# Rounding the second layer's activations on GpSimd instead of VectorE, with every engine's order rewritten

### Which function is being tuned?

```python
def attention(x, latents):             # called with x = ctx, latents = layernorm(x)
    xn, ln = layernorm(x) * gm + bm, layernorm(latents) * gl + bl
    q = ln @ Wq                        # 8 heads of 64
    k, v = split(concat([xn, ln], axis=-2) @ Wkv)
    return softmax((q / scale) @ k.T) @ v @ Wout

def act_quant(x):
    scale = 127.0 / clip(max(abs(x), axis=-1), 1e-05)
    return clip(round(x * scale), -128, 127) / scale

def ffn(x):                            # 512 -> 2048 -> 512
    h = act_quant(x) @ weight_quant(w1).T
    h = silu(depthwise_conv1d(h, conv_w, conv_b))           # 3 taps along the sequence
    return act_quant(h) @ weight_quant(w2).T

x = x + tanh(g_xattn) * attention(ctx, layernorm(x))
x = x + tanh(g_ffn) * ffn(layernorm(x))
```

### What does the change do?

The function that rounds one quarter goes from VectorE to GpSimd, with the same operation, tiles and waits, and stands in GpSimd's list behind the scaling of the quarters 0 and 1, and of 2 and 3. The lists of all five engines and the table of PSUM uses are reordered; the number of banks, the tiles and all other pieces of work stay. Some of the reordering only moves the point at which an iteration is cut. The set-up pieces are moved as well. The diff, cut to its core:

```diff
@@ the table of PSUM uses @@
+            ("amax", 0, 4, sig.am2_ready, 1, 1), ("k", 2, 1, sig.k_lo, DT, 3), ("s2", 0, 4, sig.sc2_ready, 1, 1),
+            ("v", 1, 1, sig.v_lo, KT, 2), ("ctxT", 0, 0, sig.zT_ready, 8, 2), ("q", 0, 1, sig.q_lo, 2, 1),
+            ("d1", 0, 3, sig.dq1_ready, 1, 1), ("v", 2, 1, sig.v_lo, KT, 3), ("ctxT", 1, 0, sig.zT_ready, 8, 4),
...
@@ SyncE, start of its list @@
                 if at(t, 0):
                     load_projection(0)
                 if at(t, 0):
-                    constants()
+                    load_projection(2)
                 if at(t, 0):
-                    load_projection(2)
+                    load_projection(1)
...
                 if live(t, 0):
                     load_ctx(t)
                 if at(t, 0):
-                    load_projection(1)
...
+                    constants()
@@ TensorE, part of its list @@
-                if live(t, 4):
-                    f2(t - 4, 0, 0)
...
+                if live(t, 3):
+                    f1(t - 3, 5)
+                if live(t, 4):
+                    f2(t - 4, 0, 0)
+                    f2(t - 4, 0, 1)
+                if live(t, 2):
+                    pv(t - 2, 3, par)
+                if live(t, 1):
+                    sim(t - 1, 3)
...
+                if live(t, 3):
+                    f1(t - 3, 6)
+                if live(t, 4):
+                    f2(t - 4, 0, 2)
+                    f2(t - 4, 0, 3)
+                if live(t, 3):
+                    f1(t - 3, 7)
                 if live(t, 4):
                     f2(t - 4, 1, 0)
...
@@ ScalarE, the set-up pieces @@
                 if at(t, 0):
-                    projection_hi(0)
-                if at(t, 0):
                     load_w1b()
                 if at(t, 0):
-                    projection_hi(1)
...
+                    projection_hi(0)
...
                 if live(t, 1):
                     ctx_norm(t - 1)
                 if at(t, 1):
-                    projection_hi(2)
...
+                    projection_hi(1)
@@ VectorE @@
-            def second_quant(b, i):
-                if i == 0 and due(TT * b):
-                    dve.wait_ge(sig.f2_psum, TT * b)
-                dve.wait_ge(sig.h_scaled, 4 * b + i + 1)
-                nc.vector.tensor_scalar(hq[:, 2 * i:2 * i + 2, :, :], z[:, 2 * i:2 * i + 2, :, :], MAGIC, MAGIC, ALU.add, ALU.subtract) \
-                    .then_inc(sig.hq_ready, 1)
...
             def iteration(t, par):
...
+                if live(t, 0):
+                    ctx_moments(t)
                 if at(t, 0):
                     constants()
+                if at(t, 1):
+                    projection_lo(2)
...
@@ GpSimd @@
+            def second_quant(b, i):
+                if i == 0 and due(TT * b):
+                    pool.wait_ge(sig.f2_psum, TT * b)
+                pool.wait_ge(sig.h_scaled, 4 * b + i + 1)
+                nc.gpsimd.tensor_scalar(hq[:, 2 * i:2 * i + 2, :, :], z[:, 2 * i:2 * i + 2, :, :], MAGIC, MAGIC, ALU.add, ALU.subtract) \
+                    .then_inc(sig.hq_ready, 1)
...
             def iteration(t, par):
+                if live(t, 5):
+                    hidden_scaled(t - 5, 3)
+                if live(t, 4):
+                    middle_tap(t - 4, 1)
+                if live(t, 1):
+                    kv_lo(t - 1, 0)
+                    kv_lo(t - 1, 1)
+                if live(t, 5):
+                    second_quant(t - 5, 2)
+                if live(t, 4):
+                    middle_tap(t - 4, 3)
+                if live(t, 5):
+                    second_quant(t - 5, 3)
...
                 if live(t, 4):
-                    hidden_scaled(t - 4, 0)
                     hidden_scaled(t - 4, 1)
...
+                    second_quant(t - 4, 0)
+                    second_quant(t - 4, 1)
                 if live(t, 0):
                     x_deviation(t)
...
+                if live(t, 2):
+                    probs_lo_pool(t - 2, 6)
+                if live(t, 4):
+                    hidden_scaled(t - 4, 2)
```

More of the change, by code:

```diff
@@ L422, in iteration @@
                 if at(t, 0):
-                    constants()
+                    load_projection(2)
                 if at(t, 0):
-                    load_projection(2)
+                    load_projection(1)
+                if live(t, 3):
+                    transpose_hi(t - 3, 4)
+                    transpose_lo(t - 3, 4)
+                if live(t, 4):
+                    quant_transpose(t - 4)
+                if live(t, 3):
+                    transpose_hi(t - 3, 5)
+                    transpose_lo(t - 3, 5)
+                    transpose_hi(t - 3, 6)
+                    transpose_lo(t - 3, 6)
+                    transpose_hi(t - 3, 7)
+                    transpose_lo(t - 3, 7)
+                if live(t, 2):
+                    transpose_hi(t - 2, 0)
                 if live(t, 0):
@@ L648, in iteration @@
             def iteration(t, par):
+                if live(t, 4):
+                    amax(t - 4)
+                if live(t, 1):
+                    k(t - 1, 2)
+                if live(t, 4):
+                    second_scales(t - 4)
+                if live(t, 2):
+                    pv(t - 2, 0, par)
+                if live(t, 1):
+                    v(t - 1, 1)
+                if live(t, 0):
+                    ctxT(t, 0)
+                if at(t, 1):
+                    mean(0)
+                if live(t, 2):
+                    sim(t - 2, 6)
                 if live(t, 1):
                     q(t - 1, 0)
[L651 to L655, removed]
+                if live(t, 3):
+                    first_units(t - 3)
+                if live(t, 1):
+                    v(t - 1, 2)
                 if live(t, 2):
@@ L677, in iteration @@
                     v(t - 1, 3)
+                    sim(t - 1, 2)
+                if live(t, 0):
+                    xT(t, 0)
+                if live(t, 1):
+                    q(t - 1, 1)
+                if live(t, 3):
+                    f1(t - 3, 4)
+                if live(t, 0):
+                    xT(t, 1)
+                if live(t, 3):
+                    f1(t - 3, 5)
                 if live(t, 4):
                     f2(t - 4, 0, 0)
-                if live(t, 1):
-                    sim(t - 1, 2)
-                if live(t, 4):
                     f2(t - 4, 0, 1)
[L684 to L693, removed]
                 if live(t, 2):
                     pv(t - 2, 3, par)
[L696 to L699, removed]
                 if live(t, 1):
                     sim(t - 1, 3)
-                if at(t, 1):
-                    mean(1)
                 if at(t, 2):
-                    weight_transposes(t, 17)
+                    weight_transposes(t, 21)
                 if live(t, 3):
@@ L713, in iteration @@
                 if live(t, 4):
+                    f2(t - 4, 1, 0)
+                    f2(t - 4, 1, 1)
+                    f2(t - 4, 1, 2)
                     f2(t - 4, 1, 3)
@@ L720, in iteration @@
                     sim(t - 1, 4)
+                if at(t, 1):
+                    mean(1)
                 if live(t, 2):
@@ L970, in iteration @@
                     kv_hi(t - 2, 3)
+                if at(t, 2):
+                    load_w1a()
                 if at(t, 2):
@@ L1005, in iteration @@
                 if at(t, 2):
+                    magnitudes(1)
+                if live(t, 3):
+                    probs_split(t - 3, 4)
+                if live(t, 2):
+                    k_hi_(t - 2, 2)
+                if live(t, 5):
+                    scale_rows(t - 5)
+                if live(t, 4):
+                    x1_norm(t - 4, par)
+                if live(t, 3):
+                    out_hi(t - 3, 0)
+                    exp(t - 3, 5)
+                    sums_scale(t - 3, 5)
+                if at(t, 3):
+                    tanh_of_gates()
+                if live(t, 2):
+                    v_hi_(t - 2, 1, par)
+                if live(t, 4):
+                    first_round(t - 4)
+                if live(t, 3):
+                    probs_hi(t - 3, 5)
+                    exp(t - 3, 6)
+                if live(t, 1):
+                    kv_affine(t - 1, 0)
+                if at(t, 2):
                     magnitudes(2)
                 if live(t, 3):
-                    probs_split(t - 3, 4)
-                    exp(t - 3, 5)
-                if live(t, 4):
-                    first_round(t - 4)
-                if live(t, 2):
-                    v_hi_(t - 2, 1, par)
-                if live(t, 5):
-                    scale_rows(t - 5)
-                if live(t, 3):
-                    out_hi(t - 3, 0)
-                    sums_scale(t - 3, 5)
-                if live(t, 2):
-                    k_hi_(t - 2, 2)
-                if live(t, 3):
-                    exp(t - 3, 6)
-                if live(t, 4):
-                    unit_rows(t - 4)
+                    sums_scale(t - 3, 6)
```

(157 more changed lines are left out.)

232 lines of the change are left out of this document (44 added, 188 removed).

### What does the profiler show before the change?

The page is one execution under the profiler, slowest core; times in us unless marked ns, Lnnn a source line. Parts: engine busy times, 40 slices in busy tenths (PEclk is TensorE's granted clock), DMA queues, the critical chain, the costliest instruction groups (busy, mean ns, idle before and its releaser), DMA issues. The chain is left out here.

```text
span 2109.7 us, 42478 instructions
## 1 busy us (share of the span) xinstructions
PE 1976.9 (94%) x13834; PEld 1116.6 (53%) x13896; DVE 1967.1 (93%) x3603; ACT 1757.1 (83%) x3498; POOL 972.2 (46%) x1000
## 2 busy tenths in 40 slices
PE   0989999999999999999999999999999999999865
PEld 0455555555555555555555555555555555555432
DVE  2598999999999999999999999999999999999987
ACT  2957998988998889889998988998889889998741
POOL 2322544455445445554544455445445554544343
PEclk9999999999999999999999999999999999999977
DMA  6336555565656455556455564655555556554530
GB/s 229 95 66 128 98 104 105 103 121 101 121 108 111 100 107 110 111 114 121 101 106 103 103 121 101 124 114 105 98 112 107 114 107 121 103 107 83 100 65 20
DMA packets 621752, 225.13 MB, mean 107 GB/s; under 512 B 584672, under 2 KB 584672, under 8 KB 621024
## 3 DMA queue, kind: packets, MB, share of 16 engines
q1 hardware_dynamic: 618928, 214.04, 52.1%
q10 hardware_dynamic: 2608, 8.39, 1.1%
HBM read 62.96 MB, written 16.78 MB: 38 GB/s over the span
## 5 line engine op out<-in xcount | busy, mean ns | idle before, releaser
L789 ACT ACTIVATE probs<-sim_ps,nmax 128x512 f32<-128x512 f32 x512 | 349.0, 691 | 150.3 <-DVE nmax L1110 115.4
L1463 POOL TENSOR_TENSOR p_split<-probs,p_split 128x1024 f16<-128x1024 f32 x96 | 212.8, 2217 | 357.7 <-ACT p_split L813 319.9
L1450 POOL TENSOR_TENSOR late<-late,sc 128x1024 f32<-128x1024 f32 x128 | 321.1, 2530 | 101.2 <-ACT sc L881 101.2
L1110 DVE TENSOR_REDUCE nmax<-sim_ps 128x2 f32<-128x1024 f32 x256 | 310.8, 1214 | 17.9 <-PE sim_ps L521 15.4
L635 PE MATMUL gen<-xqT,wT 128*128 128x256 bf16 x2048 | 264.7, 276 | 12.8 <-DVE late L1220 8.4
L1433 POOL TENSOR_SCALAR late<-late,cw,cb 128x256 f32<-128x256 f32 x256 | 155.1, 614 | 231.9 <-issue 216.7
L644 PE MATMUL gen<-wT,late 128*128 128x512 bf16 x962 | 243.0, 385 | 11.3 <-DVE late L1180 7.7
L635 PEld LDWEIGHTS gen<-xqT,wT 128*128 128x128 bf16 x2048 | 191.9, 99 | 94.9 <-issue 54.6
L1125 DVE SCALAR_TENSOR_TENSOR p_split<-probs,rinv,p_split 128x512 f16<-128x512 f32 x320 | 224.2, 740 | 5.4 <-ACT p_split L801 5.1
L801 ACT ACTIVATE p_split<-probs,rinv 128x512 f16<-128x512 f32 x320 | 212.2, 714 | 6.3 <-DVE rinv L1117 6.3
L472 PE MATMUL gen<-wkv_h,kvT_h 128*128 128x512 f16 x512 | 195.9, 383 | 2.3 <-DVE wT L1080 2.3
(11 more groups left out here) (135 smaller groups left out, 5057.2 us busy)
## 6 DMA issues: line engine op xcount, KB each, us to landing
cin<-in_ctx SPq DMA_DIRECT2D x32, 512.0 KB, 4.5
xin<-in_x SPq DMA_DIRECT2D x32, 512.0 KB, 4.3
late<-in_x SPq DMA_DIRECT2D x32, 512.0 KB, 4.4
out<-late SPq DMA_DIRECT2D x64, 256.0 KB, 2.1
pT<-p_split SPq DMA_TRANSPOSE x512, 3.3
late<-in_L_ffn_w ACTq DMA_DIRECT2D x1, 4096.0 KB, 18.0
wT<-in_L_xattn_Wkv SPq DMA_DIRECT2D x1, 2048.0 KB, 16.3
late<-in_L_ffn_w ACTq DMA_DIRECT2D x1, 2048.0 KB, 10.6
```

The source lines that it names most:

```text
L789: nc.scalar.activation(probs[:, s % 2, h, :], sim_ps[:, s % SIMS, h, :], ACT.Exp, bias=nmax[:, s % 2, h:h + 1], scale=1.0, accum_out=psums ...
L1110: nc.vector.tensor_reduce(nmax[:, s % 2, :], sim_ps[:, s % SIMS, :, :], AX.X, ALU.max, negate=True).then_inc(sig.max_ready, 1)
L1450: nc.gpsimd.tensor_tensor(silus(i), silus(i), rows(), ALU.mult) \
L1463: nc.gpsimd.tensor_tensor(p_split[:, s % 2, 1, :], probs[:, s % 2, :, :].rearrange("p h n -> p (h n)"), p_split[:, s % 2, 0, :], ALU.subtr ...
```

### What were the times without the change?

| | before |
|---|---|
| time, median of 3 | 2110.83 us |
| profiled execution, its own time | 2111.52 us |
| its span | 2109.7 us |
| mean granted TensorE clock | 0.982 of full speed |
| TensorE busy | 1976.9 us (94%) |
| VectorE busy | 1967.1 us (93%) |
| ScalarE busy | 1757.1 us (83%) |
| GpSimd busy | 972.2 us (46%) |

### Did it help?

The kernel now needs 6.3% more time.

The changed kernel takes 2243.8 us (median of 4 runs, 2242.26 to 2247.34) against 2110.95 us before: 1.063 times as long, 95% interval 1.0613 to 1.065, or 133 us more. The profiled execution took 2242.26 us, with a span of 2240.5 us.

A forecast was written before the change was run, and what follows sets the result against it. The prediction took TensorE and VectorE to set the pace together; -14 us (TensorE's standing still), -5 us (start) and +6 us (drain) made -13 us, so 2098 us, range 2079 to 2119 us.

The forecast's parts named there:

- What set the pace before: Middle of the run: TensorE and VectorE set the pace together, standing still 1.6 and 5.9 of 300 us.
- VectorE is relieved of 3.7 us a batch, so that TensorE's standing still comes back, 14 us.: Steady part: four roundings of 0.92 us leave VectorE each batch; only TensorE's standing still returns, put at 14 us gained.
- The rounding on GpSimd takes 2.5 us.: GpSimd: a rounded quarter takes about 2.5 us, 9.9 us a batch; load rises from 149 to about 200 of 300 us.
- The way to a slower kernel: Rounded quarters queued on GpSimd reach TensorE 0.6 us a batch too late, 19 us, ending near 2122 us; slower: chance 0.20.
- the 6 us of the drain: Drain: second layer waits for four roundings at 2.5 instead of 0.9 us, lengthening the chain by up to 6 us.
- Start and drain: Start gains 5 us as constants and Wq's rounding move behind the context's statistics or normalisation; drain loses up to 6 us.
- The first transpose's wait: Start: the 43 us wait for the normalised context shortens, counted as 5 us gained.

### Why was the prediction wrong?

The prediction was 2098 us, 0.6% faster; the change measured 2243.8 us, 6.3% slower than 2110.95 us.

- **What set the pace before.** It said that TensorE and VectorE did so together, with 1.6 and 5.9 us of standing still in 300. That was right, and the reason why the loss was large: with VectorE 98% busy, it had little slack for anything that holds it.
- **VectorE is relieved of 3.7 us a batch, so that TensorE's standing still comes back, 14 us.** This is the step that failed: the steady part lost 129 us instead (64.77 us a batch for 60.75). VectorE's work did fall, by 2.5 us a batch, but its busy time rose from 59.6 to 60.3 us a batch, because the sum took durations as fixed. In the new orders some of VectorE's low parts and a two-element scaling start while GpSimd runs its two-input scaling of 2.4 us, and end 0.02 to 0.55 us behind it: the two-element scaling took 2.24 us in the kernel after and 0.21 before. The first taps are held by up to 0.8 us behind the rounding that the change itself put on GpSimd. Held time, that is the time of VectorE's pieces above their undisturbed durations, rose from 2.0 to 5.2 us a batch.
- **The orders were taken as neutral.** The sum had no term for them in the steady part, and gave no reason. With the new orders and the roundings left on VectorE the kernel took 2217.58 us, 107 of the 133 us: 3.3 us a batch, of which 2.1 are more idle time and 1.3 more held time. A fixed part of the cost is a wait of 2.4 us a batch, made by putting the first residual right behind the result whose buffer it reuses: its store has to land first. With that residual three pieces later the changed kernel took 2199.03 us, 45 us less; the wait alone is 77 us over 32 batches, and part of what was gained went into more held time, 6.4 us a batch.
- **The rounding on GpSimd takes 2.5 us.** Mis-sized: 3.64 us, 14.5 us a batch for 9.9. The estimate scaled the middle tap, which writes float32, by its elements to a piece that writes bf16; whether the output type is the reason wasn't tried. GpSimd's load rose from 149 to 211 of 300 us, against about 200 forecast.
- **The way to a slower kernel.** It was named as rounded quarters that come too late for TensorE by 0.6 us a batch, for 2122 us (its own terms, 2098 and 19, give 2117, as the 6 us of the drain are in the 2098). The kernel did get slower, but not this way: from 300 to 2100 us TensorE waited for no rounded quarter, and its five waits for one, 21.2 us in all, are in the drain. The lateness did show where the old orders were kept on the other four engines and GpSimd alone had its new list with the roundings: 2519.09 us, with TensorE's weight loads waiting up to 6.4 us for a rounded quarter. The rounding has a share all the same: from the new orders alone to the full change it is 26 us, and with it cut to four elements a partition the changed kernel took 2154.67 us, 89 us less, as held time fell from 5.2 to 3.0 us a batch and the drain by 13 us.
- **Start and drain.** Forecast to cost 1 us more together; 2240.5 - 32 x 64.77 us against 2109.7 - 32 x 60.75 us is 2 us more. That the two figures are close is luck, as neither part came as forecast. The first transpose's wait fell from 43.0 to 36.0 us, where 5 us were to be gained, yet the first cast of a batch's quantised rows came at 188.3 us instead of 186.1. And 69.1 us lay behind the last of these casts instead of 59.8, 9 us more for 6. (The first and the last batches run faster than the steady ones, so these differences do not add up to the 2 us.)

The main cause, then: the new orders made VectorE, which had next to no slack, stand behind GpSimd's scaling (3.5 of 5.2 us held a batch) and behind a store (2.4 us a batch). With the scaling cut to two columns, and the 3.63 us roundings left on GpSimd, the changed kernel fell from 2243.8 to 2138.97 us; with the residual later as well it took 2096.24 us, 0.7% less than the kernel before (ratio 0.9927, 0.9912 to 0.9941), with TensorE busy for all of 300 us. That last kernel takes 60.30 us a batch, 14 us less over 32 batches than the kernel before, which is what the prediction had for TensorE's standing still, reached only without the scaling's work. So the rounding's place alone doesn't make the kernel slow; it did so together with the scaling next to it. Cutting the scaling also frees 9 us a batch of GpSimd. How much of the 105 us is that and how much the holding isn't separated by a run; VectorE's busy time fell by 3.5 us a batch in it, 60.3 to 56.8, and the period by 3.0. A lighter GpSimd alone isn't the explanation, as the rounding's cut took 13.6 us a batch from GpSimd and gained less, 89 us.

The Trainium skill's rule (SBUF — State Buffer, "Who interferes with whom"), that whoever issues first has the shared port pair for the whole instruction while the other is blocked, points in this direction. The trace agrees for the two-input scaling: of 45 low parts and two-element scalings of VectorE that start during one, from 400 to 1900 us, 44 wait for the rest of its 2.4 us. For the rounding the measurement differs: VectorE was held only when it started within the first 0.8 us of 3.63, and by 0.8 us at most.

What stays open: one held piece can't be priced by moving it. Two pieces moved by 2 to 3 us in the list made the kernel slower, 2307.37 us, and taking the tiny scaling off VectorE, on top of the later residual, gave 2226.69 us instead of 2199.03, as the low parts were held in its place (1117 ns a piece for 903) and VectorE's idle time rose by 1.0 us a batch. Which orders would keep VectorE clear of the scaling wasn't tried.

### What carries over to other kernels?

Before work goes from a full VectorE to GpSimd, list which of VectorE's pieces read two SBUF inputs, or are plain scalings or casts in SBUF, and which GpSimd pieces read two; in the order that results, each meeting can cost nearly the GpSimd piece's length (2.04 us of 2.40 here), however small VectorE's own piece is. Count the held time in the trace before (mean against shortest duration of a group): it is part of VectorE's busy time and doesn't leave with the work that is moved. And a piece that reuses a buffer should stand at least one store's landing behind the piece that filled it.

### What did the runs show of the hardware that I had not expected?

- The same kind of GpSimd piece, a two-step tensor_scalar, takes 555 to 616 ns for 256 float32 elements a partition with float32 out, and 3630 ns for 1024 with bf16 out: 2.2 to 2.4 ns an element against 3.5.
- The rounding on GpSimd reads SBUF, and yet a pair of VectorE's low parts that started 1.2 us into one took 1.41 us, undisturbed. A pair of first taps that started 0.07 us behind a rounding took 1.65 instead of 0.89 us.
- GpSimd is held as well: its pair of middle taps took 2.03 us at 910.02 us of the trace after, while VectorE finished its held low parts, and 1.09 us elsewhere. With the rounding cut, a GpSimd product of two elements a partition took 2.46 us, for 0.21 in the kernel before, and ended 0.05 us behind a row of six VectorE pieces with two SBUF inputs.
- TensorE's granted clock, 1.00 in the middle of most kernels, was 0.98 with the residual later, the tiny scaling on ScalarE and the roundings on GpSimd, 0.97 with the two pieces moved and 0.94 with the old orders and the new GpSimd list, that is below the 2.4 GHz level for part of the time. Their traces show TensorE or its weight loads waiting up to 2.4, 3.9 and 6.4 us at a time. A part of their time may be the clock, and not VectorE's waits; no run separates it.
